# Small TensorE products of an attention stage issued by halves of the contraction, between score products

## The edit

Steps are now taken two at a time (even t and the odd t behind it), and for each pair of steps `order(t)` gives the order in which TensorE takes the eight score blocks and the small work. Where the small work is transposes, the gate or the ranks, the order is the one of before. Where it is a product for Q and K or the output projection, each product is cut in two over the contraction (rows 0 to 63, rows 64 to 127, accumulated in `m_ps`): the first half is issued first and the four score blocks of the lower array half behind it, then the second half of the product and the four score blocks of the upper half. For V there are four pieces, one for each 128 tokens and half, each with two score blocks of the other array half behind it. In windows without scores of their own (the first and the last), products stay whole. The second half waits for the first by a semaphore, `half_s`. ScalarE and VectorE take the blocks in the new order, and empty `m_ps` behind the third block of the two steps instead of the second, where the order is a new one. The rounded copy `qk_part[0]`, made by ScalarE from PSUM before (L452), is made by GpSimd from `qk_full`; the next small work waits for `qk_fulls` where it waited for `qk_out`.

```diff
-S1_ROWS = (1, 0)
+LESS, FOR_MAX, PIECE = "less", "for max", "piece"
+PLAIN = ((LESS, 0, 0), (FOR_MAX, 0, 1), (FOR_MAX, 0, 0), (LESS, 0, 1),
+         (LESS, 1, 0), (FOR_MAX, 1, 1), (FOR_MAX, 1, 0), (LESS, 1, 1))
+BESIDE_LONG = ((PIECE, 0, 0), (LESS, 0, 1), (FOR_MAX, 0, 1), (LESS, 1, 1), (FOR_MAX, 1, 1),
+               (PIECE, 0, 1), (LESS, 0, 0), (FOR_MAX, 0, 0), (LESS, 1, 0), (FOR_MAX, 1, 0))
...
+BESIDE_TWO = ((PIECE, 0, 0), (LESS, 0, 1), (FOR_MAX, 0, 1), (PIECE, 0, 1), (LESS, 0, 0), (FOR_MAX, 0, 0),
+              (PIECE, 1, 0), (LESS, 1, 1), (FOR_MAX, 1, 1), (PIECE, 1, 1), (LESS, 1, 0), (FOR_MAX, 1, 0))
+TWO = ("v",)
+LONG = ("qk", "out")
+SHORT = ()
...
+def blocks(t, kind):
+    return [(nth, i, r) for nth, (i, r) in enumerate((i, r) for what, i, r in order(t) if what == kind)]
+def ahead_of_emptying(t):
+    return 3 if order(t) in (BESIDE_LONG, BESIDE_TWO) else 2
...
-"qk": (qk_out, u * 2 + part // 2 + 1)
+"qk": (qk_fulls, u * 2 + part // 2 + 1)
...
                             wait(pool, qk_fulls, u * 2 + half + 1)
+                            if half == 0:
+                                wait(pool, stack_in[(g + 1) % G], (w + (g + 1) // G + 1) * 192)
+                            pool.tensor_copy(qk_part[0][:, cols], qk_full[:, cols]).then_inc(qk_out, 1)
                             wait(pool, qk_out, u * 2 + half + 1)
...
-                        wait(act, stack_in[g_before], (b_before + 1) * 192)
-                        act.activation(qk_part[0][:, cols], m_ps[:, :], ACT.Identity, bias=b_qk[:, gb:gb + 1]).then_inc(qk_out, 1)
...
+                        if t % 2 == 0:
+                            if cur:
+                                wait(act, av_s, w * (WIN // 2) + t // 2 - 1)
+                            now = blocks(t, LESS)[:ahead_of_emptying(t)]
+                        else:
+                            empty_small(t, w, flags)
+                            now = blocks(t - 1, LESS)[ahead_of_emptying(t - 1):]
...
-                def do_small(work, w):
+                def do_small(work, w, i, r):
...
+                    first, final = r != 1, r != 0
+                    rows = slice(0, P) if r is None else slice(HALF * r, HALF * r + HALF)
...
+                    else:
+                        pe.wait_ge(half_s, halves)
...
-                        last = pe.matmul(m_ps[:, :], wqk[:, c, gb, :], xnT[:, c, 512 * half:512 * half + 512],
-                                         start=(c == 0), stop=(c == CC - 1))
+                        last = pe.matmul(m_ps[:, :], wqk[rows, c, gb, :], xnT[rows, c, 512 * half:512 * half + 512],
+                                         start=(c == 0 and first), stop=(c == CC - 1 and final))
...
+                        by_halves = active and cur and order(t) is not PLAIN
+                        if t % 2 == 0:
+                            count = {LESS: 0, FOR_MAX: 0}
+                            for what, i, r in order(t):
+                                if what == PIECE:
+                                    if by_halves:
+                                        small(i, r)
+                                    elif active and (i, r) == (0, 0):
+                                        small(0, None)
+                                    continue
+                                if order(t) is PLAIN and (what, i, r) == (LESS, 1, 0) and active:
+                                    small(0, None)
+                                if what == LESS and cur:
+                                    scores_less_max(count[what], i, r)
+                                elif what == FOR_MAX and here(flags, lu):
+                                    scores_for_max(count[what], i, r)
+                                count[what] += 1
```

More of the change, by code:

```diff
@@ L99, in small_work, with order @@
     return SMALL.get(t)
+LESS, FOR_MAX, PIECE = "less", "for max", "piece"
[3 more added lines that the diff above has]
+               (PIECE, 0, 1), (LESS, 0, 0), (FOR_MAX, 0, 0), (LESS, 1, 0), (FOR_MAX, 1, 0))
+BESIDE_SHORT = ((PIECE, 0, 0), (LESS, 0, 1), (FOR_MAX, 0, 0), (FOR_MAX, 0, 1), (LESS, 0, 0),
+                (PIECE, 0, 1), (LESS, 1, 0), (FOR_MAX, 1, 1), (FOR_MAX, 1, 0), (LESS, 1, 1))
+BESIDE_TWO = ((PIECE, 0, 0), (LESS, 0, 1), (FOR_MAX, 0, 1), (PIECE, 0, 1), (LESS, 0, 0), (FOR_MAX, 0, 0),
[3 more added lines that the diff above has]
+SHORT = ()
+def order(t):
+    name = SMALL[t][0] if t in SMALL else None
+    return BESIDE_TWO if name in TWO else BESIDE_LONG if name in LONG else BESIDE_SHORT if name in SHORT else PLAIN
+def blocks(t, kind):
+    return [(nth, i, r) for nth, (i, r) in enumerate((i, r) for what, i, r in order(t) if what == kind)]
+def ahead_of_emptying(t):
+    return 3 if order(t) in (BESIDE_LONG, BESIDE_TWO) else 2
 def wait(eng, sem, value):
@@ L211, in attention_and_routing @@
         v_s = sem("v_s")
+        half_s = sem("half_s")
         s1_s = sem("s1_s")
@@ L263, in taken @@
             return {
-                "o_turn": (on_s, u * 2 + part + 1), "qk": (qk_out, u * 2 + part // 2 + 1), "v": (v_s, u * 2 + part + 1),
+                "o_turn": (on_s, u * 2 + part + 1), "qk": (qk_fulls, u * 2 + part // 2 + 1), "v": (v_s, u * 2 + part + 1),
                 "max_turn": (max_rows_s, u + 1), "on_turn": (onT_s, b * 4 + part + 1), "out": (h2_s, b * NT + part + 1),
@@ L495, in window @@
                                 act.activation(oT[:, nh, :], o_ps[:, :], ACT.Copy).then_inc(oT_s, 1)
-                        empty_small(t, w, flags)
-                        if cur:
[L498 to L503, removed]
+                        if t % 2 == 0:
[5 more added lines that the diff above has]
+                            now = blocks(t - 1, LESS)[ahead_of_emptying(t - 1):]
+                        if cur:
+                            for nth, i, r in now:
+                                block = (w * WIN + t // 2 * 2) * 2 + nth
+                                act.wait_ge(s2_s, block + 1)
+                                act.activation(probs[(t // 2) % 2][:, 2 * i + r, :], s2_ps[:, block % RING, :], ACT.Exp,
                                                scale=HD ** -0.5).then_inc(exp_s, 1)
@@ L624, in window @@
                         lu, step = ahead // STEPS, ahead % STEPS
-                        empty_small(t, w, flags)
+                        if t % 2 == 0:
+                            now = blocks(t, FOR_MAX)[:ahead_of_emptying(t)]
+                        else:
+                            empty_small(t, w, flags)
+                            now = blocks(t - 1, FOR_MAX)[ahead_of_emptying(t - 1):]
                         if here(flags, lu):
@@ L629, in window @@
                                 wait(dve, neg_s, (u - 1) * 3 + 1)
[L630 to L633, removed]
+                            for nth, i, r in now:
+                                block = u * SC + step // 2 * 4 + nth
+                                dve.wait_ge(s1_s, block + 1)
+                                at = r * (PAIR * NT) + step // 2
+                                dve.tensor_reduce(half_max[:, at, i:i + 1], s1_ps[:, block % RING, :], AX.X, ALU.max).then_inc(s1_max, 1)
                             if step == STEPS - 1:
@@ L682, in _ @@
             def _(pe):
[L683 to L689, removed]
-                def do_small(work, w):
+                halves = 0
+                def do_small(work, w, i, r):
+                    nonlocal halves
@@ L692, in do_small, with turn, turn4 @@
                     name, lu, part = work
                     u, b, gb = w * G + lu, w + lu // G, lu % G
+                    first, final = r != 1, r != 0
+                    rows = slice(0, P) if r is None else slice(HALF * r, HALF * r + HALF)
+                    def turn(at, src):
+                        return pe.transpose(m_ps[:, at + rows.start:at + rows.stop], src, ident[rows, rows])
+                    def turn4(src):
+                        for c in range(CC):
+                            for n in range(2):
+                                last = turn((2 * c + n) * P, src[rows, 2 * part + n, c * P:(c + 1) * P])
+                        return last
@@ new lines, in do_small @@
+                    if first and i != 1:
+                        if name == "qk" and part % 2 == 1:
+                            wait(pe, half_s, halves)
+                        if name == "o_turn":
+                            pe.wait_ge(oT_s, u * 2 + part + 1)
+                        elif name == "qk" and part % 2 == 0:
+                            pe.wait_ge(xT_s, b * 4 + part + 2)
+                        elif name == "max_turn":
+                            pe.wait_ge(neg_s, u * 3 + 3)
+                        elif name == "on_turn":
+                            pe.wait_ge(on_s, b * G * 2 + G * 2)
+                        elif name == "x_turn":
+                            pe.wait_ge(xn_s, b * NT + 2 * part + 2)
+                        elif name == "x2_turn":
```

(83 more changed lines are left out.)

## What the kernel has to compute

```python
qkv = x @ w_qkv.T + b_qkv                      # x: layer-normed, C = 256; 16 heads of 16
scores = jnp.einsum('bhnd,bhmd->bhnm', q, k) * SCALE
attn = jax.nn.softmax(scores, axis=-1)
out = jnp.einsum('bhnm,bhmd->bhnd', attn, v)
h = h + (out @ w_out.T + b_out)
# then layer norm, sigmoid gate, top-2 of 16 experts with a capacity, gelu(x w1) w2 per expert, sum
```

## Baseline

| | |
|---|---|
| time, median of 3 runs | 4502.77 us (4499.09 to 4506.4) |
| time of the profiled execution | 4493.45 us |
| its span | 4491.7 us |
| TensorE busy | 4272.4 us, 95% |
| VectorE busy | 3461.0 us, 77% |
| ScalarE busy | 2979.4 us, 66% |
| GpSimd busy | 1589.4 us, 35% |

### One profiled run, no edit

One profiled execution on the slowest core, in us unless ns is written; L12 is line 12 of the kernel. 1 busy time (PEld: TensorE's weight loads), 2 busy tenths in 40 slices (PEclk: granted clock), 3 DMA queues, 4 the chain that ended last, 5 costly groups with the idle time before them and its releaser, 6 DMA issues. The chain is left out here.

```text
span 4491.7 us, 72339 instructions
## 1 busy us (share of the span) xinstructions
PE 4272.4 (95%) x26612; PEld 2200.5 (49%) x26612; DVE 3461.0 (77%) x6747; ACT 2979.4 (66%) x5618; POOL 1589.4 (35%) x1224
## 2 busy tenths in 40 slices
PE   5999999999999999999999999999995899999998
PEld 2333343434333333433333333334332799999997
DVE  5888889898898889898988988898871455555553
ACT  0677777777777777777777777777772344444443
POOL 2212424342323324243424233242212355555555
PEclk7999999999999999999999999999996899999999
DMA  2776423222322223322223222232210465555554
GB/s 47 160 178 156 75 43 58 39 49 39 53 39 39 39 39 58 44 39 39 39 39 53 39 39 40 39 59 42 30 25 10 102 111 105 103 100 108 105 107 67
DMA packets 223984, 291.64 MB, mean 65 GB/s; under 512 B 36880, under 2 KB 189200, under 8 KB 223632
## 3 DMA queue, kind: packets, MB, share of 16 engines
q1 hardware_dynamic: 159120, 222.86, 27.0%
q0 software_dynamic: 64512, 64.16, 10.0%
HBM read 77.24 MB, written 135.33 MB: 47 GB/s over the span
## 5 line engine op out<-in xcount | busy, mean ns | idle before, releaser
L633 DVE TENSOR_REDUCE half_max<-s_ps 128x1 f32<-128x512 f32 x4096 | 2598.1, 683 | 388.9 <-PE s_ps L779 381.8
L503 ACT ACTIVATE probs<-s_ps 128x512 f32<-128x512 f32 x4096 | 2215.7, 599 | 682.6 <-PE s_ps L786 661.2
L779 PE MATMUL s_ps<-k_stack,q_stack 48*128 48x512 f32 x4096 | 1557.5, 459 | 88.3 <-DVE half_max L633 70.0
L786 PE MATMUL s_ps<-q_stack,k_stack 50*128 50x512 f32 x4096 | 1543.3, 453 | 12.6 <-DMA k_stack<-qk_part 6.8
L786 PEld LDWEIGHTS s_ps<-q_stack,k_stack 50*128 50x128 f32 x4096 | 651.4, 185 | 1200.5 <-ACT probs L503 942.2
L807 PE MATMUL o_ps<-probs,v_sb 128*32 128x512 f32 x8192 | 1098.8, 609 | 0.0
L779 PEld LDWEIGHTS s_ps<-k_stack,q_stack 48*128 48x128 f32 x4096 | 642.4, 187 | 213.8 <-DVE half_max L633 190.3
L903 POOL DMA_INDIRECT out_rows<-y,token_of x320 | 519.7, 1624 | 474.6 <-DMA out_rows<-y,token_of 220.3
L381 POOL TENSOR_TENSOR qk_part<-qk_full,qk_part 128x512 fp32r<-128x512 f32 x128 | 163.8, 1280 | 1358.2 <-ACT qk_part L452 1358.1
L948 ACT ACTIVATE hid_full<-hid_ps 128x512 f32<-128x512 f32 x320 | 191.3, 598 | 543.0 <-PE hid_ps L1023 543.0
L1035 PE MATMUL y_ps<-w,hid 128*128 128x256 f32 x3840 | 479.4, 284 | 0.0
(11 more groups left out here) (108 smaller groups left out, 2912.1 us busy)
## 6 DMA issues: line engine op xcount, KB each, us to landing
q_stack<-qk_part SPq DMA_DIRECT2D x384, 128.0 KB, 6.0
k_stack<-qk_part SPq DMA_DIRECT2D x384, 128.0 KB, 6.6
slot_rows<-empty SPq DMA_DIRECT2D x80, 516.0 KB, 9.3
rows<-slot_rows SPq DMA_DIRECT2D x80, 516.0 KB, 4.5
out_rows<-h SPq DMA_DIRECT2D x16, 1024.0 KB, 10.2
w_raw<-in_w SPq DMA_DIRECT2D x32, 512.0 KB, 6.2
out_rows<-y,token_of POOLq DMA_INDIRECT x320, 3.9
slot_rows<-xn,slot_at POOLq DMA_INDIRECT x256
```

What stands on the lines that cost most here:

```text
L503: act.activation(probs[(t // 2) % 2][:, 2 * hp + i, :], s2_ps[:, ((w * WIN + t) * 2 + i) % RING, :], ACT.Exp, scale=HD ** -0.5).then_inc(e ...
L633: dve.tensor_reduce(half_max[:, at, step % 2:step % 2 + 1], s1_ps[:, (u * SC + step * 2 + i) % RING, :], AX.X, ALU.max).then_inc(s1_max, 1)
L779: pe.matmul(s1_ps[:, block % RING, :], q_stack[gb][at:at + KQ, pair * N + n * P:pair * N + n * P + P], k_stack[gb][at:at + KQ, cols:cols + ...
L786: pe.matmul(s2_ps[:, block % RING, :], k_stack[g][at:at + KS, hp * N + mt * P:hp * N + mt * P + P], q_stack[g][at:at + KS, cols:cols + 512 ...
```

## Timing with the edit

Run time went up by 3.1%.

The changed kernel takes 4641.35 us (median of 4 runs, 4637.86 to 4657.57) where the kernel before took 4504.59 in the same comparison: a ratio of 1.031, 95% interval 1.0283 to 1.0338, so 137 us slower.

A forecast was written before the change was run, and what follows sets the result against it. The prediction took TensorE in the attention stage as the bound: 0.26 us saved on each of 512 pairs of steps, 133 us in all, less some 35 us for new waits, giving 4405 us, range 4310 to 4540.

The forecast's parts named there:

- TensorE sets the pace: Attention stage: TensorE, busy 2929.88 of 3000 us, sets the pace; VectorE, busy 2634.35, could let go of about a tenth.
- A score alone in its half costs 0.27 us, a half product its full 1.05: Attention stage: estimated 0.27 us per score alone in its array half; a half product keeps 1.05, as columns set its time.
- the tenth of a microsecond between pairs of scores: Score pairs start 0.34 us apart against 0.24 for a whole-array 512-column product; the difference is read as unhidden weight loads.
- 1.05 + 4 x 0.27 = 2.13 us in place of 2.39: Two attention steps, without the product with V: each array half carries a half product and four scores, saving 0.26 us.
- The same saving for V: The 8 pairs of steps per window with V's product are also counted at 0.26 us saved each.
- New waits of some 35 us in all: Small work comes first, so `m_ps` must be empty 0.67 us earlier while VectorE has 4 x 0.65 us of reductions.
- The way to the other side: Loads for one half blocked while a float32 piece streams in the other; 0.4 us longer per pair, about 4700; slower 0.30.
- ScalarE's lost copy is off the path: Attention stage: the copy ScalarE no longer makes is off the path; no time was put on it.

## Afterwards

### Why the prediction failed

The forecast was a gain, 4405 us, and the measured time is 4641 us. The main cause: the scores and half products did overlap in the array, but two waits that the new order brings cost more than the overlap gave. Two steps of the attention stage with a product for Q and K, forecast to fall by 0.26 us, rose from 3.385 to 3.577 us. A score that stands behind a half product in the program reaches VectorE and ScalarE only when that half product is over; with half of each half product moved behind the first two scores, and nothing else of the order, the kernel fell from 4641 to 4542 us. And each change from one half of the array to the other, a handover, waits for the first half's end: in the trace of the changed kernel the second half starts 0.22 us later than the passes within a half follow each other. With two more handovers in each output projection and the same columns, the kernel rose to 4690 us. With the halves cut so and V whole it took 4500 us, and with all products whole again 4510, where the kernel before took 4506 and 4498 beside them.

- **TensorE sets the pace: right.** It is busy 2935 of 3000 us of the attention stage, and the growth of its two steps with products, 135 us by the trace, came back in the total.
- **A score alone in its half costs 0.27 us, a half product its full 1.05: right in size.** Four scores behind one another started over 0.80 us (1417.89 to 1418.69 us in the trace of the changed kernel), 0.27 us from one to the next, and a half product for Q and K ran 1.1 us to its modelled end. That the tenth of a microsecond between pairs of scores is weight loads, as the prediction read it, no run shows. The Trainium skill ("TensorE: Matmul & The Clock Gate", Part 3, "What overlaps and what doesn't") says that a weight load overlaps a running matmul only when it goes to another group of rows. The trace agrees on other rows: in two steps with Q and K the loads of the scores ran while the half product streamed. It does not bear out the "only": at 1418.46 us a load began in the half in which a score had just started.
- **1.05 + 4 x 0.27 = 2.13 us in place of 2.39 for two steps without their product with V: this is the step that failed.** Measured were 3.577 - 1.00 = 2.57 us for Q and K. The sum counted what the array must stream, and took it that the two halves of the array would never wait for each other or for the rings, the three PSUM banks through which each kind of score block goes. Missing were the ring's stall behind the late release, 0.24 us (it went when the release came earlier, 3.577 to 3.335), and the one handover, 0.22 us between the passes. 2.13 + 0.24 + 0.22 = 2.59; with the stall gone, 3.335 - 1.00 - 2.13 = 0.20 us were left over the sum.
- **The same saving for V: wrong in sign.** Its two steps rose by 0.48 us where 0.26 less was forecast, a miss of 0.74. V is cut into four pieces, so it hands over three times, each time 0.22 us in the trace: 0.66 of the 0.74. Its eight of a window's 32 pairs of steps with a product make 62 of the 135 us.
- **New waits of some 35 us in all, since `m_ps` must be empty earlier: the wrong wait.** The 35 us stood on no row (and a reduction of VectorE, put at 0.65 us, takes 2598.1 us / 4096 = 0.63). The prediction had VectorE in view, which empties the bank for the output. The kernel with the halves cut empties it no sooner and its steps with the output take 3.328 us, less than before, so this wait does not show. What the change of order touches first is when results are released, and out-of-order starts were taken for out-of-order completions.
- **The way to the other side, weight loads for one half blocked while a float32 piece streams in the other, about 4700 us: not what happened.** The time went that way, but not by this mechanism: four scores loaded and started while one half product ran.
- **ScalarE's lost copy is off the path: right.** The kernel with whole products and the copy on GpSimd took 1.0018 times the time of before (0.9995 to 1.004).

An argument that was there to be made: before, pairs of scores and whole products each filled both halves of the array already. The halves stream twice the columns, each in half of the array, so no array time is saved; only the tenth of a microsecond between pairs was to be had. With the late release gone, Q, K and the output stand at 3.33 us against 3.39: about 0.05 us is what was left of the 0.26, and in the kernel with V whole even that did not show clear of noise in the total.

### What to carry to other kernels

Before small work is put beside a chain that other engines live on, ask when the chain's results are released, not only when its matmuls start: put long work behind the results that others wait for, or cut it so that little stands ahead of them. Count each point where one part of an accumulation waits for another at its price, here a wait of 0.22 us, and change sides as seldom as possible. If both halves of the array are already filled, as here, ask first what packing can win besides the gaps.

### What the hardware showed that was not expected

TensorE starts out of the order of the program but releases in it. In the output projection both chunks of a half product stand ahead of the scores in the program; in the trace of the kernel after the first score started at 1457.61 us and the second chunk at 1458.13. Nothing was released before 1458.74: there the semaphore of the half product is raised, and those of the four scores follow in the order of the program at 1458.77, 1458.81, 1458.84 and 1458.88. VectorE took its first block of that half at 1458.83. The Trainium skill ("TensorE: Matmul & The Clock Gate", Part 3, "What overlaps and what doesn't") says of matmuls: "strict FIFO, no reordering", in start and end. For the ends the traces here agree; for starts in different halves of the rows they don't, and the measurement decides.

The handover stayed in every run with halves: both halves add into the same PSUM bank, and the program lets the second wait for the first. Whether a second bank would save it was not tried.
